# A graph-attention and mixture-of-experts kernel: a third w1 buffer, a new order at its ends, and a row shift in three calls

### Which function is being tuned?

```python
xn = layernorm(x); Wh = xn @ W.T
e = leaky_relu((Wh @ a1)[:, :, None] + (Wh @ a2)[:, None, :], 0.2)
attention = softmax(where(adj > 0, e, -9e15))
x = x + elu(attention @ Wh)
xn2 = layernorm(x)
# router: mean of xn2 over a batch's rows, softmax over 8 experts, scaled by capacity;
# the two best experts of each batch, weighted w[0], w[1]
y = sum_k w[k] * (gelu(xn2 @ W1[e_k] + b1[e_k]) @ W2[e_k] + b2[e_k])
out = x + layernorm(xn2 + y) * gamma + beta
```

### Which lines change?

Where the softmax's shift was made from the row's maximum in four VectorE calls, it is made in three from a score that is scaled by 1 - 0.2; the score's weights are scaled once at the start. The low parts of w1 are made by VectorE at the end of attention and in the router instead of by GpSimd beside batches 5 to 8. w1 has three buffers instead of two, its loads are put in another order, and the loop of SyncE runs one batch further ahead with them. b2 is spread in three pieces instead of two. The second half is unrolled on each engine where it was a hardware loop over pairs of batches. The first two batches of attention, the end of attention and the last two batches of the experts are put in other orders, and filler matmuls are counted anew.

```diff
-        WARM = (6, 2, 2, 7)
-        B2_FIRST = 4
+        WARM = (11, 3, 2, 7)
+        B2_PARTS = (0, 2, 5, B)
...
             def load_w1(b):
-                par = b % 2
-                if b >= 2:
-                    sp.wait_ge(s_hid_ps, KC * (b - 1))
+                if b >= 3:
+                    sp.wait_ge(s_hid_ps, KC * (b - 2))
...
-            sp.wait_ge(s_x2t_ps, B)
             sp.wait_ge(s_idx, 1)
             load_w1(1)
             load_w2(0)
+            load_w1(2)
             load_w2(1)
-            load_w1(2)
-            load_w2(2)
 
             for n in range(B):
-                if 1 <= n < B - 2:
-                    load_w1(n + 2)
+                if n + 3 < B:
+                    load_w1(n + 3)
+                if n + 2 < B:
                     load_w2(n + 2)
...
+            load_b2(0)
+            load_b2(1)
...
+            def step2(n):
+                if 0 <= n <= B - 1:
+                    norm3(n)
+                if n == 0:
+                    load_b2(2)
...
-                nc.vector.tensor_tensor(z_max[:], whx[b % 3][:, :, 1], dst_max[:], ALU.add).then_inc(s_shift, 1)
-
-            def shift_row(b):
-                dve.wait_ge(s_shift, 4 * b + 1)
-                nc.vector.scalar_tensor_tensor(out=row_max[:], in0=z_max[:], scalar=ALPHA, in1=z_max[:], op0=ALU.mult,
-                                               op1=ALU.max).then_inc(s_shift, 1)
+                nc.vector.scalar_tensor_tensor(out=z_max[:], in0=dst_max[:], scalar=-ALPHA, in1=whx[b % 3][:, :, 1],
+                                               op0=ALU.mult, op1=ALU.add).then_inc(s_shift, 1)
+
+            def shift_high(b):
+                dve.wait_ge(s_shift, 3 * b + 1)
+                nc.vector.scalar_tensor_tensor(out=shift_pos[b % 2][:], in0=dst_max[:], scalar=-1.0, in1=z_max[:],
+                                               op0=ALU.mult, op1=ALU.min).then_inc(s_shift, 1)
...
-                nc.vector.scalar_tensor_tensor(out=shift_neg[:], in0=whx[b % 3][:, :, 1], scalar=ALPHA, in1=row_max[:],
-                                               op0=ALU.mult, op1=ALU.subtract).then_inc(s_shift, 1)
-
-            def shift_high(b):
-                dve.wait_ge(s_shift, 4 * b + 2)
-                nc.vector.tensor_tensor(shift_pos[b % 2][:], whx[b % 3][:, :, 1], row_max[:], ALU.subtract).then_inc(s_shift, 1)
+                nc.vector.tensor_tensor(shift_neg[:], shift_pos[b % 2][:], whx[b % 3][:, :, 1], ALU.subtract).then_inc(s_shift, 1)
...
             shift_max(0)
-            shift_row(0)
+            shift_high(0)
             shift_low(0)
-            shift_high(0)
+            stats1(2)
             make_mask(1)
-            stats1(2)
-            stats1(3)
-            stats1(4)
+            logits(0, 0)
             masked_max(1, 0)
-            logits(0, 0)
...
+            logits(B - 1, 3)
+            split_w1_lo(0)
+            residual_pos(END)
...
             for t in range(T):
                 scale_x2_last(t)
+            split_w1_lo(1)
+            split_w1_lo(2)
...
             router_steps["weighted"] = rc[0]
+            split_w1_lo(3)
...
-            sum_z(0, END)
-            stats3(0, END)
-            aggregate3(0, END)
-            scale_gamma(0, END - 1)
-            finish(0, END - 1)
+            scale_gamma(END - 1)
+            finish(END - 1)
+            sum_z(END)
+            stats3(END)
+            aggregate3(END)
             last_stats(0)
-            scale_gamma(0, END)
             last_stats(1)
+            scale_gamma(END)
...
             last_normalize(1)
-            copy_x2t(B - 3)
             last_normalize(2)
             last_normalize(3)
+            copy_x2t(B - 3)
             scale_x2_before_last()
...
-            pipeline(act, step2, 0, B - 3, 4, 2)
-            scale_w2(0, B - 1)
-            norm_z(0, END - 1)
-            apply_gelu(0, B - 1)
-            norm_z(0, END)
+            for n in range(B - 2):
+                step2(n)
+            apply_gelu(B - 1)
+            scale_w2(B - 1)
+            norm_z(END - 1)
+            norm_z(END)
...
-            keep_busy(8)
+            keep_busy(5)
             transpose_logits(0, 0)
+            keep_busy(3, lt_ps[1])
+            project(2)
             transpose_logits(0, 1)
-            project(2)
...
-            pipeline(pe, step2, 0, B - 3, 4, 0)
-            out_part(0, B - 2)
-            hidden_part(0, B - 1)
+            for n in range(B - 2):
+                step2(n)
+            hidden_part(B - 1)
+            out_part(B - 2)
             last_out_part()
```

More of the change, by code:

```diff
@@ L148, in gat_moe_kernel @@
         x2t_lo = [sb(f"x2t_lo{i}", [P, N], F32R) for i in range(2)]
-        w1_pair = [sb(f"w1_pair{i}", [P, TOP_K, 2, F], F32R) for i in range(2)]
+        w1_pair = [sb(f"w1_pair{i}", [P, TOP_K, 2, F], F32R) for i in range(3)]
         masked_dst = [masked_even, masked_odd]
@@ L216, in gat_moe_kernel @@
         s_b2_out = sem("b2_rows_spread")
-        s_b2mix = [sem("b2_mix_loaded0"), sem("b2_mix_loaded1")]
+        s_b2mix = [sem(f"b2_mix_loaded{i}") for i in range(3)]
         s_n2e = sem("norm2_end_chain")
@@ L225, in gat_moe_kernel @@
         s_w1lo = sem("w1_low_parts_ready")
-        s_w1 = [sem("w1_loaded0"), sem("w1_loaded1")]
+        s_w1 = [sem(f"w1_loaded{i}") for i in range(3)]
         s_w2r = [sem("w2_loaded0"), sem("w2_loaded1")]
@@ L248, in gat_moe_kernel @@
         s_store = [sem("out_stored0"), sem("out_stored1")]
[L250 to L268, removed]
         router_steps = {}
@@ L422, in scale_x2 @@
                                             nb2[c % 2][:, t:t + 1], ALU.mult, ALU.add).then_inc(s_x2, 1)
[L424 to L428, removed]
             def norm2_last_pair(i):
@@ L471, in _, with load_b2, norm3 @@
             pool.wait_ge(s_b2_out, 16)
-            for i, part in enumerate((slice(0, B2_FIRST), slice(B2_FIRST, B))):
+            def load_b2(i):
+                part = slice(B2_PARTS[i], B2_PARTS[i + 1])
                 nc.gpsimd.dma_start(b2_mix[:, part, :], b2_spread[part, :].rearrange("(a b) d -> a b d", a=1).to_broadcast(
                     [P, part.stop - part.start, D])).then_inc(s_b2mix[i], 16)
-            def norm3(half, n):
-                b, h, par = batch_at(half, n)
+            load_b2(0)
+            load_b2(1)
+            def norm3(b):
+                par = b % 2
                 base = 4 * b
-                if past(half, b, 1):
+                if b >= 1:
                     pool.wait_ge(s_pch3, base)
-                if past(half, b, 2):
+                if b >= 2:
                     pool.wait_ge(s_zn, T * (b - 1))
                 pool.wait_ge(s_mv3, T * b + T)
-                waits_met(pool)
                 nc.gpsimd.tensor_scalar(veps3[:], mv3[par][:, :, 1], LN_EPS, 1.0, ALU.add, ALU.mult).then_inc(s_pch3, 1)
@@ L492, in norm3 @@
                 nc.gpsimd.tensor_tensor(nb3[par][:], nm3[:], rstd3[par][:], ALU.mult).then_inc(s_pch3, 1)
[L494 to L498, removed]
+            def step2(n):
[3 more added lines that the diff above has]
+                    load_b2(2)
+            for n in range(B - 1):
+                step2(n)
             b, par = B - 1, (B - 1) % 2
@@ L611, in scale_x2_last, with split_w1_lo @@
                                         ALU.subtract, ALU.mult).then_inc(s_x2e, 1)
+            def split_w1_lo(part):
+                es = slice(part * E // 4, (part + 1) * E // 4)
+                dve.wait_ge(s_w1hi, part + 1)
+                nc.vector.tensor_tensor(w1_parts[:, es, 1, :], w1_parts[:, es, 1, :].bitcast(F32),
+                                        w1_parts[:, es, 0, :].bitcast(F32), ALU.subtract).then_inc(s_w1lo, 1)
             def step(n):
@@ L648, in step @@
                 if 0 <= n + 1 <= B - 1:
-                    shift_row(n + 1)
+                    shift_high(n + 1)
             stats1(0)
@@ L672, in _, with split_x2t_lo @@
             shift_max(1)
+            stats1(3)
+            shift_high(1)
+            shift_low(1)
             make_mask(2)
-            shift_row(1)
-            for n in range(1, B):
-                step(n)
-            def split_x2t_lo(half, n):
-                b, h, par = batch_at(half, n)
-                if past(half, b, 2):
+            stats1(4)
+            stats1(5)
+            masked_max(2, 0)
+            logits(1, 0)
+            logits(1, 1)
+            invert_sums(0)
+            masked_max(2, 1)
+            logits(1, 2)
+            masked_max(2, 2)
+            logits(1, 3)
+            masked_max(2, 3)
+            residual_pos(0)
+            shift_max(2)
+            make_mask(3)
+            shift_high(2)
+            for n in range(2, B - 1):
+                step(n)
+            residual_neg(END - 1)
+            shift_low(B - 1)
+            stats2(END - 1)
+            logits(B - 1, 0)
+            logits(B - 1, 1)
+            invert_sums(END)
+            logits(B - 1, 2)
+            logits(B - 1, 3)
```

(193 more changed lines are left out.)

37 lines of the change are left out of this document (12 added, 25 removed).

### Where does the old version spend its time?

One profiled execution on the slowest core, in us unless ns is written; L12 is line 12 of the kernel. 1 busy time (PEld: TensorE's weight loads), 2 busy tenths in 40 slices (PEclk: granted clock), 3 DMA queues, 4 the chain that ended last, 5 costly groups with the idle time before them and its releaser, 6 DMA issues.

```text
span 287.2 us, 6697 instructions
## 1 busy us (share of the span) xinstructions
PE 256.7 (89%) x1872; PEld 227.9 (79%) x1872; DVE 234.9 (82%) x669; ACT 224.5 (78%) x513; POOL 151.9 (53%) x231
## 2 busy tenths in 40 slices
PE   7869998999878989999988699599999999999964
PEld 3449987888778878899978447499999999999954
DVE  5588999999999999999998564627777678777756
ACT  2447889998988899999999749288878797988370
POOL 4442197778988897786548312013344333334534
PEclk9988999999999999999999869999999999999997
DMA  6999356653366246441000014933454454454122
GB/s 86 232 242 184 83 91 106 113 100 66 59 108 105 55 65 111 73 54 24 2 3 0 0 47 128 311 132 117 153 166 162 149 182 166 164 183 164 55 73 74
DMA packets 40670, 31.50 MB, mean 110 GB/s; under 512 B 2401, under 2 KB 36609, under 8 KB 40641
## 3 DMA queue, kind: packets, MB, share of 16 engines
q1 hardware_dynamic: 31936, 21.72, 23.3%
q0 software_dynamic: 8704, 9.45, 22.0%
HBM read 27.48 MB, written 4.20 MB: 110 GB/s over the span
## 4 chain that ended last, share of the span: by engine, by line
PE 41%; ACT 6%; issue 3%; SPq 3%; DMA 2%; DVE 2%; POOL 1%; POOLq 0%; DVEq 0%; ACTq 0%
PE banks L1412 16%; PE banks L1259 5%; PE banks L1397 4%; PE banks L1399 4%; PE banks L1398 4%; DMA w_pair<-w_parts 2%; ACT leaky L990 2%; PE banks L1244 2%; PE banks L1236 1%; PE banks L1210 1%; PE banks L1432 1%; ACT leaky L1149 1%; ACT x2t_all L1030 1%; SPq L326 1%; SPq L335 1%
## 5 line engine op out<-in xcount | busy, mean ns | idle before, releaser
L1259 PE MATMUL banks<-whx,prob_t 128*128 128x129 f32 x512 | 67.9, 277 | 2.8 <-ACT h_att L1000 2.5
L1259 PEld LDWEIGHTS banks<-whx,prob_t 128*128 128x128 f32 x512 | 61.8, 192 | 5.7 <-issue 5.7
L421 POOL TENSOR_SCALAR x_all<-x_all,rstd,nb 128x128 f32<-128x128 f32 x56 | 42.3, 766 | 2.9 <-POOL nb L410 2.9
L1244 PE MATMUL banks<-ident,logit 128*128 128x128 f32 x256 | 37.1, 278 | 4.8 <-DVE logit L577 4.0
L1025 ACT ACTIVATE prob_t<-banks 128x512 f32<-128x512 f32 x64 | 38.3, 640 | 3.7 <-PE banks L1244 3.6
L487 POOL TENSOR_SCALAR veps<-mv 128x4 f32<-128x4 f32 x15 | 7.1, 472 | 60.7 <-DVE mv L857 60.7
L1139 ACT ACTIVATE logit<-logit,nb,rstd 128x128 f32<-128x128 f32 x60 | 24.8, 484 | 17.3 <-POOL nb L492 17.3
L1244 PEld LDWEIGHTS banks<-ident,logit 128*128 128x128 f32 x256 | 29.9, 143 | 6.4 <-DVE logit L577 6.2
L404 POOL TENSOR_TENSOR rstd<-var,minus_half 128x8 f32<-128x8 f32 (+1 forms) x20 | 33.6, 1679 | 0.4
L1412 PEld LDWEIGHTS banks<-w2s,masked_even 128*128 128x128 f32 x256 | 29.7, 192 | 0.5
L1397 PE MATMUL banks<-x2t_hi,w_pair 128*128 128x512 f32 x64 | 26.8, 418 | 3.5 <-DMA w_pair<-w_parts 3.5
(11 more groups left out here) (151 smaller groups left out, 569.8 us busy)
## 6 DMA issues: line engine op xcount, KB each, us to landing
adj_sb<-in_adj_dram POOLq DMA_DIRECT2D x16, 512.0 KB, 7.1
w_pair<-w_parts SPq DMA_DIRECT2D x30, 256.0 KB, 2.3
x_all<-in_x_dram SPq DMA_DIRECT2D x16, 256.0 KB, 2.8
w2r<-in_L_ffn_W_dram SPq DMA_DIRECT2D x32, 128.0 KB, 2.1
out_dram<-prob_t SPq DMA_DIRECT2D x15, 256.0 KB, 2.3
w_parts<-in_L_ffn_W_dram SPq DMA_DIRECT2D x1, 1024.0 KB, 8.3
b_mix<-b_spread POOLq DMA_DIRECT2D x1, 768.0 KB, 6.7
b_mix<-b_spread POOLq DMA_DIRECT2D x1, 256.0 KB, 4.3
```

The source lines that it names most:

```text
L421: nc.gpsimd.tensor_scalar(x_all[:, b, tile], x1_all[:, b, tile], rstd12[c % 4][:, 1, t:t + 1], nb2[c % 2][:, t:t + 1], ALU.mult, ALU.add). ...
L1244: last = nc.tensor.transpose(lt_ps[t % 2][:, c * P:(c + 1) * P], logit[:, t, c * P:(c + 1) * P], ident[:])
L1259: last = nc.tensor.matmul(into[:, 0:D + 1], prob_t[:, t, c * P:(c + 1) * P], whx[b % 3][:, c, 2:WHX], start=(c == 0), stop=(c == T - 1))
```

### How fast was the old version?

| what | us |
|---|---|
| median of 3 runs (290.0 to 292.25) | 291.31 |
| the profiled execution, its time | 289.25 |
| the profiled execution, its span | 287.2 |
| TensorE busy | 256.7 (89%) |
| VectorE busy | 234.9 (82%) |
| ScalarE busy | 224.5 (78%) |
| GpSimd busy | 151.9 (53%) |

### What did the forecast say?

It took VectorE as the limit in attention and TensorE in the expert stage. Terms -2.0 - 1.0 - 0.5 - 0.7 - 3.0 + 2.5 = -4.7 us made 286.6 us, range 283.2 to 290.0 us.

### Did it help?

Change in run time: -3.6%.

The changed kernel took 279.64 us (median of 4 runs, 279.3 to 282.68) against 290.76 us (4 runs, 290.0 to 292.25) for the kernel before: a ratio of 0.9635, 95% interval 0.9556 to 0.9714, 11.1 us less. The profiled execution's span fell from 287.2 to 277.9 us, 9.3 us less. In the later comparisons the kernel before spread over two groups, 283.1 to 286.8 us (10 runs, median 285.63) and 288.6 to 292.9 us (21 runs; one of 419.74 us left out), and since its four runs above all lie in the longer group, the changed kernel is 11.1 us ahead of that one and only some 6.0 us ahead of the shorter one, of which no run was traced.

What follows compares the result with a forecast made beforehand.

Steps and rivals of the forecast that it cites:

- The subtractions for w1's low parts: Attention: w1's low parts leave GpSimd for VectorE, mostly into its idle time near the router; counted 0.5 us.
- The wait for batch 2's w1: Expert stage: TensorE's one large wait, 3.50 us for batch 2's w1, shrinks as the load goes out earlier; 3.0 us.
- The reason given for that wait: Expert stage: w1's load was issued after both w2 loads and needed batch 0's buffer; less b2 traffic beside it.
- The lead-in: Start of attention: waits of 0.91 and 1.31 us; later statistics behind first logits, batch 2 projected earlier; 2.0 us expected.
- The row shift in three calls: Attention on VectorE: one of four small calls goes, 0.07 us for each of about 14 batches, 1.0 us.
- The router: TensorE waits 2.22 us for ScalarE's scaling of batch 14; norm tiles put earlier and more filler matmuls give 0.7 us.
- The end: Last expert batches: batch 14's sum comes 4.4 us late on VectorE, earlier matmuls give part back; 2.5 us charged.
- The way to a slower kernel: Lead-in stays load-bound, w1 lands late, end loses 4.4 us, only 1.7 us won elsewhere: about 294 us; slower 0.06.

### Why was the prediction right on the direction and wrong on the size?

The kernel became 11.1 us faster than in the four runs of the kernel before beside it; the prediction said 4.7 us (286.6 us, range 283.2 to 290.0), and the time lies below the range. The main cause is the loads where the experts start: with the third w1 buffer, the new load order and the smaller pieces of b2 all put back as before, and everything else as changed, the kernel took 287.09 us (10 runs, 284.12 to 287.7) in place of 279.64 us, 7.4 us more (6.0 us in the two traced runs, 285.68 against 279.70 us), and TensorE waited 3.56 us for w1 again. The second cause is the four subtractions moved from GpSimd to VectorE: put back alone they made it 283.26 us, 3.6 us more. These medians come from different comparisons, and the changed kernel was timed in the first of them only, so they are good to about a microsecond or two, not to a tenth.

- **The subtractions for w1's low parts, -0.5 us: the step that failed most.** It priced them by where VectorE's new work would lie, and never asked what GpSimd's old work did to VectorE. In the kernel before, a VectorE call on 128 x 4 numbers took 1.12 us instead of 0.15 us in each of four batches, because GpSimd's 1.28 us subtraction had started 0.19 us before it, and VectorE is the limit there. The four batches together fell by 3.75 us. Put back on GpSimd they gave 3.5 us back; moved alone in the kernel before they took 3.9 us off the same batches. In the list of groups the call stands with a mean of 0.39 us, where a like call beside it has 0.15 us, and with a median of 0.15 us and a longest of 1.13 us: the trace that the prediction was made from shows the hold. The Trainium skill's page "SBUF — State Buffer", section "SBUF: two separate sides", says that a VectorE instruction with two SBUF inputs and a GpSimd operation that reads SBUF exclude each other for the whole instruction, and whoever starts first keeps the other out. The traces agree: the held call ended 0.03 us after GpSimd's operation, both with a 1.28 us and with a 0.63 us operation (one that reads a single tensor, put in the same place of the changed kernel), and a VectorE call that reads one tensor, still running when GpSimd's operation started, did not keep it out.
- **The wait for batch 2's w1, -3.0 us: right in place, short in size.** The trace of the kernel before shows 3.50 us of waiting and the stage gave 3.86 us. The price left out that TensorE can come out of such a wait at half clock. With the loads put back, the granted clock was 0.50 after a wait of 3.56 us, and the hidden part behind it took 5.29 us in place of 2.84 us; with only the subtractions moved in the kernel before, it was 0.50 after a wait of 5.20 us, and that part took 5.28 us. In the profiled execution of the kernel before, the granted clock stayed at 1.00 after its wait of 3.50 us, so that trace could not show this cost; whether its other runs had it was not traced.
- **The reason given for that wait, the buffer and the order, with b2 only named beside them: right for w1, short for w2.** With three buffers and the new order but b2 in two pieces, batch 2's w1 landed in 2.3 us and TensorE did not wait for it, but 1.62 us for batch 1's w2 (282.98 us). With two buffers and the old order but b2 in three pieces it did not wait for w1 either (282.18 us), but its clock was at 0.50 during batch 0's hidden part, and w1 landed only about 0.4 us before it was used; at full clock a wait of about 1.6 us is the estimate, from the 3.1 us that the low clock added and the 1.1 us by which the load could have gone out earlier. The 1 MB of b2 in one go is the load that others run beside: the DMA engines' share was 0.96 and above during the wait for w1. The Trainium skill's page "DMA: Bandwidth & Descriptors", section "Issuing engines are not separate DMA queues", says that transfers run on the same 16 engines and interleave whoever starts them. The trace agrees: b2 goes out from GpSimd's queue, w1 and w2 from SyncE's, and 256 KB of w1 took 6.51 us in the chain of the kernel before where the median of all such loads is 2.3 us.
- **The lead-in, -2.0 us: right**, -1.85 us: the first logits start 3.1 us earlier, and one of the two waits is gone.
- **The row shift in three calls, -1.0 us: too high.** The period fell from 8.75 to 8.69 us in the batches where VectorE has no gap, close to the 0.07 us counted, but the last five batches, from 111.04 to 151.81 us before and 105.14 to 145.91 us after, took 40.77 us in both kernels. The ten batches that no subtraction touched lost 0.30 us together.
- **The router, -0.7 us: right in kind**, -1.11 us. TensorE's wait fell from 2.22 to 0.35 us, and the sum that opens the router ran at full clock, 0.95 us where it had taken 1.71 us at a granted clock of 0.50 to 0.74. Later in the router the clock fell all the same, to 0.50 from 160 to 162 us.
- **The end, +2.5 us: right in kind, too high.** Batch 14's sum did start 4.0 us later against batch 13's output part (4.4 us were foreseen), and the end came 1.58 us later. The last matmuls, 3.74 us at full clock instead of 5.44 us, and done by the time their statistics were wanted, gave the rest back.
- **The way to a slower kernel, about 294 us: summed wrongly.** It let the lead-in and w1 give nothing and the end lose 4.4 us; the terms left standing are 1.0 + 0.5 + 0.7 = 2.2 us, not 1.7, which makes 293.5 us. None of its three parts came: the lead-in gave 1.85 us, w1 was not waited for, and the end lost 1.58 us.

Not tried: the new order of TensorE at the end with the old order of VectorE.

### What carries over to other kernels?

Before an operation is moved off an engine, look at what runs beside it at that moment on the engine that shares its memory path: the longest call of a group beside its median shows that a tiny call was held, and the profile counts the hold as busy time. A wait of TensorE for a load costs more than its length when the clock is low behind it, and one trace may be of an execution that was spared, as the one of the kernel before was here. Where a large broadcast and small urgent loads go out together, ordering the urgent ones first is not enough for all of them; cut the broadcast and send late what is used late.

### What did the runs show of the hardware that was not expected?

- Where VectorE had no idle time, the hold went into the batch almost whole: 1.28 us of GpSimd work beside each of four batches added 0.81 to 0.97 us to each, and 0.63 us of it 0.15 to 0.33 us.
- GpSimd's 128 x 512 operation from fp32 took 1.28 us with two tensors to read and 0.63 us with one, each within 0.01 us in all four batches.
- After waits of nearly the same length, 3.50 and 3.56 us, the granted clock stayed at 1.00 in one trace (the kernel before) and fell to 0.50 in the other (the changed kernel with its loads put back), with stretches below full clock from 176 to 184 us; after 5.20 us, in the kernel before with the subtractions moved, it was 0.50 as well.
